# Recurrent cross-attention: attention times context as three products of split operands

### What does this kernel compute?

```python
def _L1_xattn_ref(slots, P, Wq, Wk, Wv, gru_wih, gru_whh, ...):
    Pn = rmsnorm(P, input_norm_w)
    k_proj = Pn @ Wk.T
    v_proj = Pn @ Wv.T
    for _ in range(3):
        sn = rmsnorm(slots, slot_norm_w)
        q_proj = sn @ Wq.T
        scores = jnp.einsum('bkd,bmd->bkm', q_proj, k_proj) * SCALE
        attn = jax.nn.softmax(scores, axis=-2)
        attn = attn / (jnp.sum(attn, axis=-1, keepdims=True) + EPS)
        updates = jnp.einsum('bkm,bmd->bkd', attn, v_proj)
        slots = gru_cell(updates, slots, gru_wih, gru_whh, gru_bih, gru_bhh)
    return slots
```

### What does the change do?

The attention rows are normalised: ScalarE multiplies each exponential tile by its reciprocal sum and rounds it to f32r (`phA`, `phB`), and VectorE writes the low part (`plA`, `plB`). The normalised context is split once per batch (`pv`) and has a column of ones and one of zeros behind it. TensorE makes three products of 258 columns of each pair of tiles, the context tile `m` in the outer loop. The exponentials go to `S1` and `S0`, and `PH` takes the place of `HB`. For the second pair the first expert layer's rows are loaded into `SN` and `CN` at once, and its context behind their use; ScalarE's wait on that combination is dropped. Some row constants move to a region that is freed, and a few semaphores are merged.

```diff
-    "act": ("ctxT0 ctxT1 kk0 kk1 slotT0 sq0 slotT1 sq1 sn0",
-            "expA0 expB0 sn1 expA1 uT0 expB1 ha0 ra0 na0 za0 hb0 rb0 uT1 nb0 zb0 "
+    "act": ("ctxT0 ctxT1 kk0 kk1 slotT0 sq0 slotT1 sq1 sn0 pv0 pv1",
+            "expA0 phA0 expB0 sn1 phB0 expA1 uT0 expB1 phA1 ha0 phB1 ra0 na0 za0 hb0 rb0 uT1 nb0 zb0 "
             "ha1 +sq0 ra1 na1 za1 hb1 +sn0 rb1 nb1 zb1 +sq1 +hi0 +hi1 !xnT0",
-            "lt0 exp0 >slotT0 >ctxT0 >kk0 xnT1 >sq0 lt1 exp1 >slotT1 >ctxT1 >kk1 >sq1 >sn0",
+            "lt0 exp0 >slotT0 >ctxT0 >kk0 xnT1 >sq0 lt1 exp1 >slotT1 >ctxT1 >kk1 >sq1 >sn0 >pv0 >pv1",
...
-    "dve": ("ctxT0 ctxT1 kk0 kk1 combine0 slots0 combine1 slots1 slotT0 ve0 slotT1 sn0 snlo0",
-            "maxA0 ve1 maxB0 vp0 sn1 snlo1 upd0 maxA1 uT0 maxB1 0:combine0 0:combine1 vp1 1:ctx0 2:ctx1 "
+    "dve": ("ctxT0 ctxT1 kk0 kk1 combine0 slots0 combine1 slots1 slotT0 ve0 slotT1 sn0 snlo0 pv0 pv1",
+            "maxA0 rcA0 ve1 plA0 maxB0 rcB0 sn1 plB0 snlo1 upd0 maxA1 uT0 rcA1 maxB1 plA1 rcB1 plB1 0:combine0 0:combine1 1:ctx0 2:ctx1 "
             "ga0 za0 1:slots0 2:slots1 upd1 gb0 uT1 zb0 ga1 +ve0 za1 !stats0 !final0 +sn0 +snlo0 gb1 zb1 +lo0 +lo1 !xnT0",
-            "choose0 place0 >slotT0 >ctxT0 stats1 final1 >kk0 xnT1 choose1 place1 >slotT1 >ctxT1 >ve0 >kk1 >sn0 >snlo0",
+            "choose0 place0 >slotT0 >ctxT0 stats1 final1 >kk0 xnT1 choose1 place1 >slotT1 >ctxT1 >ve0 >kk1 >sn0 >snlo0 >pv0 >pv1",
...
+            PH = [sb(f"PH{h}", [P, 2, TT, T], F32R, shared) for h in two]
...
-        VP = [sb(f"VP{h}", [P, TT, D + 4], F32, part_c) for h in two]
+        PV = [sb(f"PV{h}", [P, 2, TT, D + 2], F32R, part_c) for h in two]
...
+        scores = [[S1[h][:, 0:2].rearrange("p j d -> p (j d)"), S1[h][:, 2:4].rearrange("p j d -> p (j d)"), S0[h][:, 0], S0[h][:, 1]]
+                  for h in two]
...
-        def rows_in(m, n):
-
-            return rows_of[n if m == 1 else n % 2]
+        def rows_in(m, n, kk):
+
+            if m == 0 and n >= 2:
+                return (SN, CN)[kk][n % 2][:]
+            return rows_of[n][:, kk]
...
             for n, h in of_pair[1]:
                 sp.dma_start(residual(n, h)[:], x_base[0, n].rearrange("(j p) d -> p j d", p=P)).then_inc(sem(f"second_in{h}"), 16)
+                results_in(0, n, h)
+            for n, h in of_pair[1]:
+                sp.wait_ge(sem("combined"), n + 1)
                 sp.dma_start(context_in(n, h)[0], ctx_in[n].rearrange("(j p) d -> p j d", p=P)).then_inc(sem(f"second_in{h}"), 16)
-            for n, h in of_pair[1]:
-                sp.wait_ge(sem("combined"), n - 1)
-                results_in(0, n, h)
...
+                    for v in two:
+                        pool.memset(PV[v][:, :, :, D:D + 2].bitcast(F32), 0.0).then_inc(sem("pool_c"), 1)
+                    pool.wait_ge(sem("pool_c"), 19)
+                    for v in two:
+                        pool.memset(PV[v][:, 0, :, D:D + 1].bitcast(F32), 1.0)
...
-                        act.activation(HB[h][:, j], bank(h, j), ACT.Exp, bias=SM[h][:, 1, j:j + 1], scale=1.0 / 16,
+                        act.activation(scores[h][j], bank(h, j), ACT.Exp, bias=SM[h][:, 1, j:j + 1], scale=1.0 / 16,
                                        accum_out=SM[h][:, 2, j:j + 1]).then_inc(sem("sexp"), 1)
+                elif stage in ("phA", "phB"):
+                    for j in (0, 1) if stage == "phA" else (2, 3):
+                        act.wait_ge(sem("srecip"), TT * q + j + 1)
+                        act.activation(PH[h][:, 0, j], scores[h][j], ACT.Copy, scale=SM[h][:, 3, j:j + 1]).then_inc(sem("p_hi"), 1)
+                elif stage == "pv":
+                    act.wait_ge(sem("pn"), n + 1)
+                    if n >= 2:
+                        act.wait_ge(sem("upd_ps"), 2 * ITERS - 1 + h)
+                    act.activation(PV[h][:, 0, :, 0:D], context_in(n, h)[1][:], ACT.Copy).then_inc(sem("kk_hi"), 1)
...
-                    if stage == "ha" and n < 2 and it == 0:
-                        act.wait_ge(sem("combined"), n + 3)
...
-                elif stage == "vp":
-
-                    dve.wait_ge(sem("sexp"), TT * (q + 1))
-                    values = context_in(n, h)[1]
-                    if it == 0:
-                        dve.wait_ge(sem("pn"), n + 1)
-                    step(dve.reciprocal(SM[h][:, 3], SM[h][:, 2]))
-                    chained()
-                    dve.tensor_copy(VP[h][:, :, D:D + 1], SM[h][:, 3].unsqueeze(2))
-                    for j in range(TT):
-                        ins = dve.tensor_scalar(VP[h][:, j, 0:D], values[:, j], SM[h][:, 3, j:j + 1], None, ALU.mult)
-                    ins.then_inc(sem("vp"), 1)
+                elif stage in ("rcA", "rcB"):
+
+                    for j in (0, 1) if stage == "rcA" else (2, 3):
+                        dve.wait_ge(sem("sexp"), TT * q + j + 1)
+                        dve.reciprocal(SM[h][:, 3, j:j + 1], SM[h][:, 2, j:j + 1]).then_inc(sem("srecip"), 1)
+                elif stage in ("plA", "plB"):
+                    for j in (0, 1) if stage == "plA" else (2, 3):
+                        dve.wait_ge(sem("p_hi"), TT * q + j + 1)
+                        dve.scalar_tensor_tensor(out=PH[h][:, 1, j], in0=scores[h][j], scalar=SM[h][:, 3, j:j + 1], in1=PH[h][:, 0, j].bitcast(F32),
+                                                 op0=ALU.mult, op1=ALU.subtract).then_inc(sem("p_lo"), 1)
+                elif stage == "pv":
+                    dve.wait_ge(sem("kk_hi"), value_count(n))
+                    dve.tensor_tensor(PV[h][:, 1, :, 0:D], context_in(n, h)[1][:], PV[h][:, 0, :, 0:D].bitcast(F32), ALU.subtract).then_inc(sem("kk_lo"), 1)
...
-                    pe.wait_ge(sem("vp"), q + 1)
-                    for j in range(TT):
-                        for m in range(TT):
-                            ins = pe.matmul(bank(h, j)[:, 0:D + 1], HB[h][:, m, j * P:(j + 1) * P], VP[h][:, m, 0:D + 1], start=m == 0, stop=m == TT - 1)
+                    if q == 0:
+                        pe.wait_ge(sem("cw_lo"), 1)
+                    if it == 0:
+                        pe.wait_ge(sem("kk_lo"), value_count(n))
+                    pe.wait_ge(sem("sexp"), TT * (q + 1))
+                    for m in range(TT):
+                        pe.wait_ge(sem("p_lo"), TT * q + m + 1)
+                        for j in range(TT):
+                            ins = product(pe, bank(h, j)[:, 0:D + 2], parts(PH[h], m, slice(j * P, (j + 1) * P)), parts(PV[h], m), m == 0, m == TT - 1)
```

More of the change, by code:

```diff
@@ L131, in build @@
         colv = sb("colv", [P, NCOLS])
-        rowv = sb("rowv", [P, NROWS])
         minus_half = sb("minus_half", [P, TT])
@@ L135, in build @@
         tanh_g = sb("tanh_g", [P, 4])
-        bb = sb("bb", [P, D])
-        g1 = sb("g1", [P, D])
-        be1 = sb("be1", [P, D])
         iota_e = sb("iota_e", [P, E])
@@ L159, in build @@
             HB = [sb(f"HB{h}", [P, HC, T], F32, shared) for h in two]
+        with ExitStack() as shared:
+            PH = [sb(f"PH{h}", [P, 2, TT, T], F32R, shared) for h in two]
         third_split = sb("third_split", [P, 2, C * F2 * 2 + F2 // P * D], F32R)
@@ L225, in build @@
         NC = sb("NC", [P, TT, D], F32, part_a)
+        rowv = sb("rowv", [P, NROWS], F32, part_a)
+        bb, g1, be1 = [sb(name, [P, D], F32, part_a) for name in ("bb", "g1", "be1")]
         part_m = [ExitStack(), ExitStack()]
@@ L356, in slot_count, with key_count, value_count @@
             return n // 2 * (ITERS + 1) + it + 1
+        def key_count(n):
+            return n // 2 * 4 + n % 2 + 1
+        def value_count(n):
+            return n // 2 * 4 + n % 2 + 3
         def split_count(n, it):
@@ L673, in table_pe @@
         def table_pe(pe, m):
-            pe.wait_ge(sem("total"), m + 1)
+            pe.wait_ge(sem("chosen"), (m + 1) * (B + 1))
             pe.matmul(PS[:, 5, 2 * P:2 * P + E], ones_bf[:], rbf[0][:, 0, 0], start=True, stop=True).then_inc(sem("count_ps"), 1)
         def table_dve(dve, m, step, chained):
-            dve.tensor_copy(rbf[0][:, 0, 0], carry[:, 0]).then_inc(sem("total"), 1)
-            dve.wait_ge(sem("total"), m + 1)
+            dve.tensor_copy(rbf[0][:, 0, 0], carry[:, 0]).then_inc(sem("chosen"), 1)
+            dve.wait_ge(sem("chosen"), (m + 1) * (B + 1))
             step(dve.memset(carry[:, 0], 0.0))
@@ L776, in results_in @@
                 for kk in range(2):
-                    sp.dma_start(rows_in(m, n)[:, kk], results[m][(kk * B + n) * T:(kk * B + n + 1) * T].rearrange("(j p) d -> p j d", p=P))\
-                      .then_inc(sem(f"rows{h}" if m == 0 or n < 2 else f"second_in{h}"), 16)
+                    sp.dma_start(rows_in(m, n, kk), results[m][(kk * B + n) * T:(kk * B + n + 1) * T].rearrange("(j p) d -> p j d", p=P))\
+                      .then_inc(sem(f"rows{h}" if n < 2 else f"second_in{h}"), 16)
             moe_sp(sp, 0)
@@ L791, in _ @@
                 raw_in(sp, 1, e)
```

(24 more changed lines are left out.)

### What does the profiler show before the change?

One profiled execution on the slowest core, in us unless ns is written; L12 is line 12 of the kernel. 1 busy time (PEld: TensorE's weight loads), 2 busy tenths in 40 slices (PEclk: granted clock), 3 DMA queues, 4 the chain that ended last, 5 costly groups with the idle time before them and its releaser, 6 DMA issues.

```text
span 1309.7 us, 17730 instructions
## 1 busy us (share of the span) xinstructions
PE 1122.4 (86%) x5875; PEld 884.8 (68%) x5875; DVE 738.5 (56%) x1888; ACT 384.2 (29%) x705; POOL 375.3 (29%) x312
## 2 busy tenths in 40 slices
PE   7999899898767577899999977999999749999991
PEld 5568575685656454676887835787878439998990
DVE  5576736767344435555655554445453746666664
ACT  3131230313133224234243333243332123333330
POOL 2423161322444540001111133010101464544710
PEclk8999999999898878999999989999999969999996
DMA  9001060000566643000000000000000586555416
GB/s 324 1 0 33 3 202 8 1 1 17 160 189 181 207 127 105 22 1 1 1 1 2 1 33 34 1 1 1 1 1 1 162 259 204 153 148 169 129 56 209
DMA packets 90852, 102.93 MB, mean 79 GB/s; under 512 B 18336, under 2 KB 75936, under 8 KB 90656
## 3 DMA queue, kind: packets, MB, share of 16 engines
q1 hardware_dynamic: 65920, 59.85, 15.1%
q0 software_dynamic: 20240, 36.72, 9.1%
q10 hardware_dynamic: 4624, 5.51, 1.2%
HBM read 73.31 MB, written 28.74 MB: 78 GB/s over the span
## 4 chain that ended last, share of the span: by engine, by line
PE 47%; DVE 16%; another core or an unknown queue 11%; issue 7%; DMA 6%; ACT 5%; POOL 4%; SPq 3%; DVEq 1%; POOLq 0%; ACTq 0%
PE PS L210 11%; PE PS L212 10%; PE PS L211 10%; PE PS L1710 6%; PE PS L1600 2%; POOL routed L843 2%; PE PS L1572 2%; DMA results<-y,place_of 2%; POOL rstd L836 1%; DMA split<-down_w 1%; DVE SM L1397 1%; DVE hs L588 1%; PE PS L1628 1%; DMA places<-routed 1%
## 5 line engine op out<-in xcount | busy, mean ns | idle before, releaser
L836 POOL TENSOR_TENSOR rstd<-ve,minus_half 128x4 f32<-128x4 f32 x40 | 40.5, 1013 | 359.9 <-DVE ve L1099 215.0
L535 POOL DMA_INDIRECT results<-y,place_of x80 | 78.2, 978 | 186.6 <-DVE y L624 110.4
L1484 PE MATMUL PS<-ones_bf 128*128 128x512 bf16 x393 | 105.8, 417 | 16.6 <-DMA routed<-S,dest 13.5
L210 PE MATMUL PS<-xt,split 128*128 128x256 f32 x312 | 90.8, 291 | 9.3 <-issue 6.2
L1710 PE MATMUL PS<-VP,HB 128*128 128x257 f32 x384 | 85.8, 382 | 4.4 <-DVE VP L1410 4.4
L211 PE MATMUL PS<-xt,split 128*128 128x256 f32 x312 | 89.5, 287 | 0.0
L212 PE MATMUL PS<-xt,split 128*128 128x256 f32 x312 | 89.4, 287 | 0.0
L1484 PEld LDWEIGHTS PS<-ones_bf 128*128 128x128 bf16 x393 | 39.7, 107 | 70.4 <-issue 39.4
L843 POOL DMA_INDIRECT routed<-S,dest x64 | 66.8, 1044 | 67.0 <-DVE dest L1179 49.5
L1710 PEld LDWEIGHTS PS<-VP,HB 128*128 128x128 f32 x384 | 72.5, 190 | 17.4 <-DVE VP L1410 7.3
L210 PE MATMUL PS<-split,hs 128*128 128x256 f32 x184 | 59.5, 324 | 24.1 <-DVE hs L588 23.2
(11 more groups left out here) (339 smaller groups left out, 2970.7 us busy)
## 6 DMA issues: line engine op xcount, KB each, us to landing
xg<-routed SPq DMA_DIRECT2D x42, 256.0 KB
HB<-results SPq DMA_DIRECT2D x16, 512.0 KB, 5.8
routed<-blank SPq DMA_DIRECT2D x20, 264.0 KB, 6.8
raw<-gate_w SPq DMA_DIRECT2D x8, 512.0 KB
raw<-up_w SPq DMA_DIRECT2D x8, 512.0 KB
raw<-down_w SPq DMA_DIRECT2D x8, 512.0 KB
split<-m_w POOLq DMA_DIRECT2D x12, 256.0 KB, 3.3
split<-gate_w POOLq DMA_DIRECT2D x6, 512.0 KB
```

Source lines behind the costliest of these rows:

```text
L210: pe.matmul(out_, a[1], b[0], start=first, stop=False)
L535: pool.indirect_dma_start(out=results[m], out_offset=bass.IndirectOffsetOnAxis(ap=place_of[:, a:a + 1], axis=0), in_=w.y[:, a], in_offset= ...
L836: pool.tensor_tensor(rstd[h][:], ve[h][:], minus_half[:], ALU.pow).then_inc(sem("rstd_ready"), 1)
L1484: pe.matmul(free.rearrange("p (a b) -> p a b", b=P), ones_bf[:], ones_bf[:].unsqueeze(1).to_broadcast([P, TT, P]), start=True, stop=True)
```

### How fast was the old version?

| what | value |
|---|---|
| device time, median of 3 | 1306.93 us (1305.28 to 1307.9) |
| the profiled execution's own time | 1311.5 us |
| its span | 1309.7 us |
| TensorE busy | 1122.4 us, 86% |
| VectorE busy | 738.5 us, 56% |
| ScalarE busy | 384.2 us, 29% |
| the product's matmuls, line 1710 | 384 records, 85.8 us |
| TensorE busy, 600 to 700 us | 95.61 us of 100 |
| granted TensorE clock, 600 to 700 us | 0.98 |

### What did the forecast say?

TensorE was taken to bound the recurrent stage. The terms -7 (second batch), 0 (first batch), +4 (context split) and -3 (first iteration) gave -6 us: 1301 us, range 1289 to 1315.

### What happened to the run time?

The edit cost 0.57% of the run time.

The changed kernel takes 1314.47 us (median of 10 runs, 1311.72 to 1319.47), the kernel before 1307.77 us (10 runs, 1304.67 to 1313.71): the ratio on record, an estimate with an interval and not the quotient of the two medians, is 1.0057, with a 95% interval from 1.0037 to 1.0077. It is slower by some 7 us, where 6 us less was forecast.

A forecast was written before the change was run, and what follows sets the result against it.

The forecast's parts named there:

- falls under the gate products: Recurrent stage, second batch of a pair: longer operand work hides under TensorE's gate products, so six products save 7 us.
- The product of split operands: TensorE, attention and context: 48 matmuls of 258 columns every 0.12 us take 5.8 us, 1.2 us less a product.
- The first batch: forecast 0: First batch's six products: operand work is on the path, last quarter ends near 701.8 us like the old product; zero.
- strongest way to a slower kernel: First batch's ScalarE-VectorE ping-pong ends 3 us later in each of six iterations: 18 us more, 1319 us; slower 0.23.
- Splitting the context: forecast +2 us a pair: Ahead of each pair's first maximum: two VectorE and two ScalarE passes added, about 2 us a pair, 4 in all.
- The first iteration: forecast -3 us from the order of the combining: First iteration: second batch's product no longer waits behind the next pair's combining, perhaps 3 us saved, no row behind it.

### Why was the prediction wrong?

Slower was measured: 1314.47 against 1307.77 us, ratio 1.0057 (1.0037 to 1.0077), where 1301 us was forecast. That the time still lies inside the stated 1289 to 1315 us is the width of that range and no merit of the mechanism.

**Main cause.** Iterations are numbered from 0. The second batch's operand work (attention rows rounded by ScalarE, low parts by VectorE) does not lie in slack in iterations 1 and 2 of the first pair. There VectorE's fixed list also normalises the next pair's context and slots ahead of the scaling of the second batch's product. That scaling used to end just when TensorE wanted it (728.03 us, against 728.1). It now starts 4.3 us later, TensorE stands idle for 4.1 us in each of the two iterations, and its granted clock is 0.5 (1.2 GHz) for the transpositions and the nine matmuls behind them. The two iterations take 78.3 and 66.3 us instead of 72.2 and 60.2 (the second counted up to VectorE's first pass on the residual). With the slots' normalisation put behind the scaling, and all the rest of the change kept, the kernel took 1304.03 us (10.4 us less); with the second batch's low parts left out in these two iterations it took 1301.5 us (13 us less). With four VectorE passes added to the old kernel at the same place, 2.4 us in all, each of the two iterations got 2.4 us longer and the kernel took 1314.49 us (ratio 1.006), with the same four passes in the second pair 1308.97 us (ratio 1.0008, 0.9986 to 1.003).

**The step that failed: "falls under the gate products".** The prediction held that the second batch's longer operand work is hidden under TensorE's gate products, so that all six of its products bring their whole 1.2 us. In the first iterations and in the second pair they did; in iterations 1 and 2 of the first pair, TensorE waits for the result of just that work, and each iteration gets 6.1 us longer. The prediction compared the added passes with the gate products that TensorE has between the two batches, and stopped there. They are indeed over before the product starts (716.6 us, the product at 718.2). But what stands behind them in VectorE's list is pushed back too, and its last item has TensorE waiting. The step holds in the second pair (its iteration 1 takes 71.56 instead of 72.18 us) and fails in the first, and the sum had no term for what the first pair's VectorE list holds between the second batch's exponentials and the scaling.

**The clock was left out.** Filling the idle stretch with 18 filler matmuls kept the granted clock at 1.00 and made each of the two iterations 2.5 us shorter, with the wait still there; of the 6.1 us an iteration loses, 2.5 are the clock and 3.6 the wait. The Trainium skill, "TensorE: Matmul & The Clock Gate", section "🎯 Why this matters for your kernels", asks for no long idle gaps between bursts of matmuls; the trace agrees, with a fall behind 4.1 us of idle time, and none behind the 2.2 us that the passes added to the old kernel made.

**The product of split operands was sized right.** Forecast were 5.8 us at 0.12 us a matmul, 1.2 us less than the plain product. The second batch's product in iteration 2 of the first pair had a start every 0.12 us from 718.20 us, and the next work started at 723.96: 5.8 us. What it saved is read best in iteration 0, where TensorE waits for nothing behind it: from the product's first matmul to the transposition, with the same matmuls between, 11.10 us before (572.62 to 583.72) and 9.90 us after (568.34 to 578.24), the forecast 1.2 us.

**The first batch: forecast 0, measured +0.6 us in iterations 1 and 2.** The prediction let the first batch's longer operand work end where the old product ended. The ping-pong of VectorE and ScalarE went nearly as laid out: the second pair of maxima started at 693.61 us (forecast 693.3 for an iteration that starts 0.65 us earlier), the last low part was ready at 700.54 us (forecast 700.4). But the prediction let only a quarter of the matmuls be left then. The third tile's low part came only at 699.8, so half of them (2.9 us) were left from 699.93 on, and VectorE could read the result at 703.11 instead of 701.86 us, 1.25 us later in an iteration that starts 0.65 us later. The second pair shows the same 0.6 us. In iteration 0 of either pair the result came 0.4 us earlier than before, counted from ScalarE's copy of the transposed slots. The prediction's strongest way to a slower kernel, 3 us more from this ping-pong in each of six iterations, did not come about: the kernel is slower by another path.

**Splitting the context: forecast +2 us a pair.** In the first pair VectorE had waited 1.75 us for TensorE's scores ahead of its first maximum (from 535.56 to 537.31 us). The two passes (2.35 us) now fill that wait, and the first maximum starts 0.4 us later, counted from ScalarE's copy of the first batch's transposed slots (16.9 instead of 16.4 us). The second maximum starts 17.8 us behind that copy in both kernels, so nothing of it is left: 0, not 2. In the second pair the first batch's result comes as much earlier as in the first, so no cost shows there either.

**The first iteration: forecast -3 us from the order of the combining.** The prediction expected that the second batch's product had been waiting for VectorE's combining of the next pair. There was nothing to gain. In the old kernel the second batch's scaled context was ready at 570.3 us, though it stood behind the combining, and its product started at 572.62 us, right behind other matmuls. From ScalarE's copy of the first batch's transposed slots to the end of iteration 0 (520.88 to 611.45 us before, 516.99 to 605.96 after) the stretch became 1.6 us shorter: 0.4 us up to the first batch's result and 1.2 us from the second batch's cheaper product.

**Where the rest of the time lies.** From VectorE's first pass on the residual behind the first pair to the end of the second pair's first iteration the changed kernel took 135.2 us and the old one 138.0 us. Of these 2.8 us, 1.7 lie in that first iteration (from ScalarE's copy of the second batch's transposed slots 88.1 instead of 89.8 us), where the same two gains as in the first pair show. The other 1.1 us lie ahead of it (25.9 instead of 26.9 us); three kernels of the old form took 26.3 to 26.9 us there and four of the changed form 25.9 to 27.4, so they are not put down to the change.

**What stays open.** The stretches of the recurrent stage add up to +12.3 us (two iterations), -2.8 us (between the pairs), -1.6 us (first iteration), -0.6 us (iteration 1 of the second pair) and -0.2 us (from there to the second expert layer, 116.95 and 117.16 us), together +7.1 us, near the 6.7 us between the medians. These sums don't settle the whole kernel: the two profiled executions as wholes differ by 1.3 us alone (spans of 1311.0 and 1309.7 us), as the changed kernel's was also 3.9 us shorter ahead of the recurrent stage (up to ScalarE's copy at 516.99 and 520.88 us) and 1.9 us shorter from the second expert layer on. The old kernel's profiled execution took 3.7 us more than its median (1311.5 against 1307.77 us), the changed one's 1.7 us less (1312.79 against 1314.47 us). Ahead of the stage three traces of the old form took 520.9 to 524.9 us and four of the changed form 516.4 to 518.4 us; what of that is the change and what the spread between executions is not shown.

### What carries over to other kernels?

When work is added to an engine that is not the bottleneck, follow its ordered list to the next result that the bottleneck waits for, and do so in each iteration that has other items in the list: here the same added passes cost nothing in one pair of batches and, with the lower clock behind the wait, 6 us an iteration in the other. A wait that the profile does not show may be one of zero length, with no slack behind it; compare the end of the producer with the end of the consumer's other work. Put preparatory work for later stages behind the results that the bottleneck needs now.

### What did the runs show that was not expected?

- An idle stretch of 4.1 us cost TensorE 2.5 us more in lower clock, so the loss was 1.7 times what the wait alone made of it (6.1 against 3.6 us); an idle stretch of 2.2 us at the same place left the clock at 1.00.
- The product waits for the low part of each of four tiles by itself, yet its matmuls of 258 columns kept their 0.12 us within each half; the records of its weight loads, 0.19 us each, are longer than that step, and they overlap each other and the matmuls.
- The stretch between the pairs took 135.2 to 138.9 us in the profiled executions of seven kernels (three of the old form, four of the changed one): 3.7 us, more than half of the effect under study. Intervals between marks inside the recurrent stage agreed to 0.1 us (72.18 to 72.21 us for an untouched iteration of the old form, 71.53 to 71.56 us for one of the changed form), so they told the cause where the medians were too coarse.
